# First expert layer: start on group 0's tokens alone, and run the other groups' norms, transposes, logits and choices inside its loop

### What does this kernel compute?

```python
def _layernorm(x, axis=-1, eps=1e-05):
    m = jnp.mean(x, axis=axis, keepdims=True)
    v = jnp.var(x, axis=axis, keepdims=True)
    return (x - m) / jnp.sqrt(v + eps)
...
    def _L1_conv_ref(x, w1, w2, w_enc, b_enc):
...
        h = jnp.maximum(y @ w1.T, 0.0)
        s = jax.nn.sigmoid(h @ w2.T)
        return x * s[:, :, None, None]
...
    def _L1_ffn_ref(x, gate_w, gate_b, w1, w2, w3):
...
        logits = jnp.einsum('bsd,de->bse', x, gate_w) + gate_b
        probs = jax.nn.softmax(logits, axis=-1)
        top_probs, top_idx = jax.lax.top_k(probs, 2)
        top_probs = top_probs / jnp.sum(top_probs, axis=-1, keepdims=True)
        dispatch = jnp.sum(jax.nn.one_hot(top_idx, n_experts, dtype=x.dtype) * top_probs[..., None], axis=-2)
        h1 = jnp.einsum('bsd,edh->bseh', x, w1)
        h2 = jnp.einsum('bsd,edh->bseh', x, w2)
        hidden = jax.nn.silu(h1) * h2
        expert_out = jnp.einsum('bseh,eho->bseo', hidden, w3)
        return jnp.einsum('bseo,bse->bso', expert_out, dispatch)
```

### What does the change do?

Only group 0 is gated, normalised, transposed and given its logits before the first expert. The statistics of groups 1 to 3 are begun on VectorE and finished on GpSimd, and their norms, transposes, copies and logits run on ScalarE and TensorE between the first ten experts of group 0. The choice is made in three parts (group 0; group 1; groups 2 and 3) of 8, 8 and 16 tiles instead of two of 16; the two weights are 0.5 ± 0.5·tanh of half the difference of the two best logits, so that Exp and the reciprocal go. A one-element Silu stands ahead of the layer. Each group's choice is stored with one DMA instead of four. The scaling of the next layer's weights (`prep_scalar`) moves from every second expert to the last eight of group 0.

```diff
@@ -1303,7 +1304,9 @@
             dve.tensor_scalar(hq[:, :], ps[0:C // 2, 2, 0:B], 0.0, None, ALU.max).then_inc(m["v_h"].sem, 1)
             prep_vector(dve)
             e1_weights_vector(dve)
-            for g in range(G):
+
+            def apply(g):
+
                 sl = slice(g * TG, (g + 1) * TG)
                 dve.wait_ge(*m["v_sb_ps"](g + 1))
                 gate = ps[:, GATE[g], 0:BG * C].rearrange("p (q rc) -> p q rc", q=QG)
@@ -1312,7 +1315,25 @@
                 xc = tok_tmp[g % 2][:, :, :]
                 vlink(dve.tensor_tensor(xc.rearrange("p (q h r) c -> p q h (r c)", h=2, r=2), u4, gate, ALU.mult))
                 dve.tensor_tensor(X[:, sl, :], X[:, sl, :], xc, ALU.add).then_inc(m["x3"].sem, 1)
-                ln_stats_of(dve, g, m["x3"], e1["var"])
+
+            apply(0)
+            dve.wait_ge(*m["x3"](1))
+            ln_stats(dve, 0, X[:, 0:TG, :], e1["var"])
+            apply(1)
+            apply(2)
+            dve.wait_ge(*e1["rstd"](1))
+            for t in range(TG // 2):
+                last = dve.tensor_scalar(U[:, t, :], X[:, t, :], rstd[:, t:t + 1], nmr[:, t:t + 1], ALU.mult, ALU.add)
+            last.then_inc(e1["fs"].sem, 1)
+            apply(3)
+            e1_bn(dve, 1)
+
+        def e1_bn(dve, g):
+
+            dve.wait_ge(*m["x3"](g + 1))
+            for t in range(g * TG, (g + 1) * TG):
+                last = dve.bn_stats(ST[:, t, :], X[:, t, :])
+            last.then_inc(e1["bn"].sem, 1)
...
-        GATE = (4, 5, 7, 2)
+        GATE = (4, 5, 7, 3)
...
+        def choose(dve, ch, k, step):
+
+            mm, ne = ch.mm, ch.ne
+            score, hot, placed = ch.space[k]
+            first, end = ch.tiles[k]
+            n = end - first
+            r = [x[:, first:end] for x in r8]
+            rv = bcm(rev[:, 0:ne], n)
+            if step == 0:
+                dve.wait_ge(*mm["lg_ps"](end // TG))
+                logits = ps[:, 6, first * ne:end * ne].rearrange("p (t e) -> p t e", e=ne)
+                if ch.scale is None:
+                    dve.tensor_tensor(score, logits, bcm(ch.bias, n), ALU.add).then_inc(mm["lg_in"].sem, 1)
+                    dve.wait_ge(*mm["lg_in"](k + 1))
...
+            if step == 1:
+                vlink(dve.tensor_reduce(r[0], score, X_AXIS, ALU.max))
+            if step == 2:
+                vlink(dve.tensor_tensor(score, score, bc(r[0], ne), ALU.subtract))
+            if step == 3:
+                vlink(dve.scalar_tensor_tensor(hot, score, 0.0, rv, ALU.is_equal, ALU.mult))
+            if step == 4:
+                vlink(dve.tensor_reduce(r[1], hot, X_AXIS, ALU.max))
+            if step == 5:
+                vlink(dve.tensor_tensor(hot, hot, bc(r[1], ne), ALU.is_equal))
+            if step == 6:
+                vlink(dve.scalar_tensor_tensor(score, hot, -1e30, score, ALU.mult, ALU.add))
+            if step == 7:
+                dve.tensor_reduce(r[2], score, X_AXIS, ALU.max).then_inc(mm["second"].sem, 1)
+                dve.wait_ge(*mm["second"](k + 1))
+            if step == 8:
+                vlink(dve.tensor_tensor(score, score, bc(r[2], ne), ALU.is_equal))
+            if step == 9:
+                vlink(dve.tensor_tensor(score, score, rv, ALU.mult))
+            if step == 10:
+                vlink(dve.tensor_reduce(r[5], score, X_AXIS, ALU.max))
+            if step == 11:
+                dve.wait_ge(*mm["tanh"](k + 1))
+                dve.tensor_scalar(r[6], r[3], 0.5, 0.5, ALU.mult, ALU.add)
+                dve.tensor_scalar(r[7], r[3], -0.5, 0.5, ALU.mult, ALU.add)
+                vlink(dve.tensor_tensor(score, score, bc(r[5], ne), ALU.is_equal))
+            if step == 12:
+                dve.tensor_tensor(hot, hot, bc(r[7], ne), ALU.mult)
+                vlink(dve.tensor_tensor(score, score, bc(r[6], ne), ALU.mult))
+            if step == 13:
+                for t in range(0, n, TG):
+                    out_, one, two = [x[:, t:t + TG, :].rearrange(order, r=2, i=4) for x, order in
+                                      ((placed, "p (r i) e -> p i r e"), (hot, "p (i r) e -> p i r e"), (score, "p (i r) e -> p i r e"))]
+                    last = dve.tensor_tensor(out_, one, two, ALU.add)
+                last.then_inc(mm["top"].sem, 1)
+        CHOICE_STEPS = 14
...
+        def choice_scalar(act, ch, k):
+
+            first, end = ch.tiles[k]
+            act.wait_ge(*ch.mm["second"](k + 1))
+            act.activation(r8[3][:, first:end], r8[2][:, first:end], ACT.Tanh, scale=0.5).then_inc(ch.mm["tanh"].sem, 1)
+
+        def choice_transpose(pe, ch, k, bank):
+
+            pe.wait_ge(*ch.mm["top"](k + 1))
+            first, end = ch.tiles[k]
+            flat, size = ch.space[k][2].rearrange("p t e -> p (t e)"), TG * ch.ne
+            for j in range((end - first) // TG):
+                last = pe.transpose(ps[0:size, bank, j * P:(j + 1) * P], flat[:, j * size:(j + 1) * size], ident[:, :])
+            last.then_inc(ch.mm["dt_ps"].sem, 1)
...
+        def choice_move(act, ch, k, bank):
+
+            first, end = [t // TG * P for t in ch.tiles[k]]
+            act.wait_ge(*ch.mm["dt_ps"](k + 1))
+            act.activation(disp_rows[0:TG * ch.ne, first:end], ps[0:TG * ch.ne, bank, 0:end - first], ACT.Copy).then_inc(ch.mm["dt"].sem, 1)
+
+        def choice_store(sp, ch, k):
+
+            sp.wait_ge(*ch.mm["dt"](k + 1))
+            first, end = [t // TG for t in ch.tiles[k]]
+            for g in range(first, end):
+                sp.dma_start(ch.rows[g].rearrange("(e q s) -> q e s", e=ch.ne, q=TG),
+                             disp_rows[0:TG * ch.ne, g * P:(g + 1) * P]).then_inc(ch.stored, 16)
+            sp.wait_ge(ch.stored, 16 * end)
 
...
@@ -1517,9 +1637,27 @@
                 last = dve.tensor_copy(gw_both[half(r), r, :], gw[half(r), :])
             last.then_inc(s_gw, 1)
 
+        def e1_pool_stats(pool, g):
+
+            sl = slice(g * TG, (g + 1) * TG)
+            st = ST[:, sl, :]
+            pool.wait_ge(*e1["bn"](g))
+            pool.tensor_tensor(mean2x[:, sl], st[:, :, 1], st[:, :, 4], ALU.add)
+            plink(pool.tensor_tensor(mean_diff[:, sl], st[:, :, 1], st[:, :, 4], ALU.subtract))
+            pool.tensor_tensor(m2_between[:, sl], mean_diff[:, sl], mean_diff[:, sl], ALU.mult)
+            plink(pool.tensor_tensor(m2_sum[:, sl], st[:, :, 2], st[:, :, 5], ALU.add))
+            pool.tensor_scalar(m2_between[:, sl], m2_between[:, sl], 0.25, 1e-5, ALU.mult, ALU.add)
+            plink(pool.tensor_scalar(m2_sum[:, sl], m2_sum[:, sl], 1.0 / C, None, ALU.mult))
+            pool.tensor_tensor(nmean[:, sl], mean2x[:, sl], neghalf[:, sl], ALU.mult)
+            plink(pool.tensor_tensor(vpe[:, sl], m2_sum[:, sl], m2_between[:, sl], ALU.add))
+            plink(pool.tensor_tensor(rstd[:, sl], vpe[:, sl], neghalf[:, sl], ALU.pow))
+            pool.tensor_tensor(nmr[:, sl], nmean[:, sl], rstd[:, sl], ALU.mult).then_inc(e1["rstd"].sem, 1)
+
         def e1_pool(pool):
 
-            ln_pool(pool, 1e-5, e1["var"], e1["rstd"])
+            ln_rstd(pool, 0, 1e-5, e1["var"], e1["rstd"])
+            for g in range(1, G):
+                e1_pool_stats(pool, g)
...
@@ -1638,33 +1776,26 @@
...
         E1_PAIRED = 10
+        E1_CHOICE_AT = {(0, 12): 1, (1, 10): 2}
...
-        E1_FIRST_OUT = {2: (0,), 3: (1,), 6: (2,), 7: (3,), 8: (4, 5), 9: (6, 7)}
-        E1_FIRST_W = {5: (0,), 6: (1,), 7: (2,), 8: (3, 4, 5), 9: (6, 7)}
+        E1_FIRST_OUT = {1: (0,), 2: (1,), 6: (2, 3), 7: (4, 5), 8: (6,), 9: (7,)}
+        E1_FIRST_W = {6: (0, 1), 7: (2, 3), 8: (4, 5), 9: (6,)}
...
@@ -1685,12 +1816,25 @@
 
             def early():
 
+                choose(dve, ch1, 0, 0)
+                e1_bn(dve, 2)
+                for step in range(1, 4):
+                    choose(dve, ch1, 0, step)
+                gate(0, 0)
+                for step in range(4, CHOICE_STEPS):
+                    choose(dve, ch1, 0, step)
+                gate(0, 1)
+                e1_bn(dve, 3)
                 for e in range(2, E1_PAIRED):
                     for x in E1_FIRST_W.get(e, ()):
                         weigh(0, x)
                     gate(0, e)
-                    if e >= 4:
-                        router_top2(dve, mm, route1, 1, E1, e - 4)
+                    for step in {5: (0, 1, 2), 6: (3, 4), 7: (5, 6), 8: (7, 8)}.get(e, ()):
+                        choose(dve, ch1, 1, step)
+                weigh(0, E1_PAIRED - 3)
+                choose(dve, ch1, 2, 0)
+                for step in (9, 10):
+                    choose(dve, ch1, 1, step)
...
-            router_logits(dve, mm, route1, 0, E1, b_gw[:, :], 6)
-            for step in range(2):
-                router_top2(dve, mm, route1, 0, E1, step)
-            router_logits(dve, mm, route1, 1, E1, b_gw[:, :], 7)
-            for step in range(2, 5):
-                router_top2(dve, mm, route1, 0, E1, step)
-            gate(0, 0)
-            for step in range(5, 9):
```

(200 more changed lines are left out.)

### What did one profiled run look like?

How to read it: one execution, slowest core, us unless ns; L and a number is a source line. 1 busy time by engine, 2 the same in 40 slices (tenths; PEclk the granted TensorE clock), 3 DMA queues, 4 the chain that set the end, 5 groups by cost and what they waited for, 6 DMA issues and landing times.

```text
span 638.8 us, 10423 instructions
## 1 busy us (share of the span) xinstructions
PE 575.5 (90%) x3570; PEld 306.4 (48%) x3570; DVE 401.3 (63%) x1157; ACT 315.1 (49%) x557; POOL 274.2 (43%) x354
## 2 busy tenths in 40 slices
PE   7888795797999999999999997998999999997883
PEld 6676532694223333333335667972333333467652
DVE  5644589576679776866867854743953333537466
ACT  3324665365334353353355646554555555337484
POOL 6600714160154366598696400720425242436263
PEclk9998797578999999999999998989999999999796
DMA  4720000030552443434420000025322232000001
GB/s 120 135 46 2 2 0 2 0 67 1 140 132 67 114 93 87 111 68 101 97 67 17 17 1 2 17 48 135 73 66 67 66 77 56 1 2 2 2 1 67
DMA packets 33045, 34.62 MB, mean 54 GB/s; under 512 B 11305, under 2 KB 20545, under 8 KB 32929
## 3 DMA queue, kind: packets, MB, share of 16 engines
q1 hardware_dynamic: 32992, 33.95, 23.0%
HBM read 32.50 MB, written 1.44 MB: 53 GB/s over the span
## 4 chain that ended last, share of the span: by engine, by line
PE 67%; DVE 17%; POOL 5%; ACT 4%; issue 4%; DMA 2%; SPq 1%; DVEq 0%; POOLq 0%; ACTq 0%
PE ps L2524 8%; PE ps L2514 8%; PE ps L1897 7%; PE ps L1838 7%; PE ps L1830 7%; PE ps L423 5%; PE ps L2624 3%; DVE ST L489 2%; PE ps L2260 2%; DMA disp_all<-disp_dram 2%; PE ps L765 2%; PE ps L2934 1%; POOL out_acc L1467 1%; PE ps L2236 1%; DVE tk L1091 1%
## 5 line engine op out<-in xcount | busy, mean ns | idle before, releaser
L1467 POOL TENSOR_TENSOR out_acc<-out_acc,tok_tmp 128x512 f32<-128x512 f32 x88 | 113.8, 1293 | 173.8 <-DVE tok_tmp L2417 90.5
L1770 ACT ACTIVATE act_pair<-ps 128x1024 f32<-128x1024 f32 x64 | 65.5, 1023 | 105.5 <-PE ps L1830 103.4
L1830 PE MATMUL ps<-tokP,w_raw 64*128 64x512 f32 x256 | 69.5, 620 | 3.3 <-ACT act_pair L1770 3.3
L1838 PE MATMUL ps<-tokP,w_raw 64*128 64x512 f32 x256 | 63.3, 607 | 1.6 <-DVE hid_four L1677 1.0
L2514 PE MATMUL ps<-tokP,w 64*128 64x512 f32 x256 | 63.8, 616 | 0.0
L1683 DVE TENSOR_TENSOR tok_tmp<-ps,disp_all 128x512 f32<-128x512 f32 x60 | 41.2, 689 | 32.3 <-PE ps L1897 22.7
L534 ACT ACTIVATE U<-X,nmr,rstd 128x64 f32<-128x64 f32 x120 | 41.8, 429 | 21.7 <-POOL nmr L512 17.2
L2417 DVE SCALAR_TENSOR_TENSOR tok_tmp<-ps,b,disp_all 128x512 f32<-128x512 f32 x28 | 21.0, 750 | 49.0 <-PE ps L2524 39.8
L423 PE MATMUL ps<-ones 128*128 128x128 f32 x328 | 49.0, 308 | 0.0
L2469 ACT ACTIVATE hid_four<-ps,b 128x1024 f32<-128x1024 f32 x32 | 33.9, 1111 | 29.5 <-PE ps L2514 29.5
L2469 ACT ACTIVATE tok_split<-ps,b 128x1024 f32<-128x1024 f32 x32 | 33.9, 1110 | 25.8 <-PE ps L2514 25.8
(11 more groups left out here) (471 smaller groups left out, 1030.9 us busy)
## 6 DMA issues: line engine op xcount, KB each, us to landing
disp_all<-disp_dram SPq DMA_DIRECT2D x44, 512.0 KB, 6.5
w_raw<-in_L_ffn_w SPq DMA_DIRECT2D x4, 512.0 KB, 9.4
disp_all<-disp_dram SPq DMA_DIRECT2D x4, 384.0 KB, 5.2
XIN<-in_x SPq DMA_DIRECT2D x4, 256.0 KB, 3.5
w_raw<-in_L_ffn_W SPq DMA_DIRECT2D x2, 512.0 KB, 6.1
out<-XIN SPq DMA_DIRECT2D x4, 256.0 KB, 2.2
fc_raw<-in_L_conv_upfc_w SPq DMA_DIRECT2D x1, 512.0 KB, 4.7
w<-in_L_ffn_w SPq DMA_DIRECT2D x1, 512.0 KB, 10.1
```

What stands on the lines that cost most here:

```text
L1467: pool.tensor_tensor(out_acc[i % 2][:, :], out_acc[i % 2][:, :], weighed[p % 2], ALU.add).then_inc(mm["acc"].sem, 1)
L1770: act.activation(act_pair[n % 2][:, :], ps[:, 0:2, :].rearrange("p r s -> p (r s)"), ACT.Silu).then_inc(mm["act"].sem, 1)
L1830: last = pe.matmul(ps[:, r, :], w12_raw[half(r), 0, e, :], tokP[half(r), i * CHUNK:(i + 1) * CHUNK], start=True, stop=True)
L1838: last = pe.matmul(ps[:, h2_bank(n) + r, :], w12_raw[half(r), 1, e, :], tokP[half(r), i * CHUNK:(i + 1) * CHUNK], start=True, stop=True)
```

### How long did it take before?

| | value |
|---|---|
| median of 3 runs | 643.63 us (638.95, 643.91, 643.63) |
| the profiled execution, its own time | 640.54 us |
| its span in the profile | 638.8 us |
| mean granted TensorE clock | 0.943 |
| busy share of the span | TensorE 90%, VectorE 63%, ScalarE 49%, GpSimd 43% |
| chain of work that ended last | TensorE 67%, VectorE 17%, GpSimd 5%, ScalarE 4% |

### What was expected?

Before the first expert the kernel was taken as bound by normalising, transposing and choosing all four groups. 15 us earlier less 4.5 us given back made about 10.5 us less: 633 us, range 627 to 640.

### What happened to the run time?

The kernel now needs 0.66% less time.

The changed kernel takes 636.50 us (median of 20 runs, 632.31 to 638.78); the kernel before, timed beside it, 641.35 us (median of 20, 635.11 to 644.59). The ratio is 0.9934 with a 95% interval of 0.9912 to 0.9955: by it the change is 4.2 us, or 0.66%, faster (the medians lie 4.85 us apart). The profiled execution took 636.09 us with a span of 634.3 us, 4.5 us under the span before; its mean granted clock is 0.942.

The account below looks back on a forecast made before the run.

Parts of the forecast that it names:

- The first Silu runs near 137, some 15 us earlier: Before the first expert: group 0's norms, half on VectorE, end near 133.5; transposes, copy and logits add about 3 us.
- The wait for the weights moves by 16 us and does not eat the gain: Group 0's choice ends near 143.5 instead of 158.98 and its weights land near 155, so the early start is kept.
- Transposes and logits of three groups cost 4.5 us in the early loop: Early loop of group 0, TensorE already busy 16.64 of 18.40 us: about 1.5 us a group given back.
- the other side that the forecast named: Ten early experts bound by ScalarE and VectorE, each Silu and product 1.5 us later, plus a falling clock: about 645 us.
- The choices on VectorE mostly fit beside it, with half a microsecond of new waits lost here and there: Early loop: ScalarE norms of 2.76 us a group and VectorE's choices mostly fit beside TensorE's work, losing half a microsecond.
- Whatever the loop gains at its start should reach the end: From 171.4 on TensorE is busy 35.19 of 36.60 us, so the gain at the loop's start should last.

### Why was the prediction right in its direction and too large in its size?

The prediction said 633 us, 10.5 us less, with a range of 627 to 640. The measured 636.5 us lies in the range, and the direction held; but the gain is 4.2 us, 0.66%, so "faster by over 1%", held likeliest at 0.79, did not come, and "within 1%" (0.15) did. That the time came as near as 3.5 us to the forecast is in part luck: the forecast starts from 643.63 us, and the kernel before, timed beside the changed one, took 641.35.

The main cause: the experts of the layer do start 12.9 us earlier, but TensorE gives back 5.2 us among the first ten experts, mostly for work moved into the loop, and 4.7 us at one place of group 1. There it stands idle for 2.38 us until VectorE has ended the third choice (that of groups 2 and 3), and then runs two groups of matmuls at a granted clock of 0.65. With those VectorE steps moved earlier, in part to where nine small products had stood, and TensorE's order unchanged, the loss at this place was 0.56 us and TensorE did not wait; the kernel took 630.35 us, a ratio to the kernel before of 0.9871 against 0.9934. With only the transposes and their copy moved four experts later, the loss was 1.2 us and the kernel took 632.77 us. The place shows the cause better than the kernel's time: of the 7.0 us between the spans of the first of these runs and of the changed kernel, 3.3 lie behind the layer, where the same code ran at another clock.

- *"The first Silu runs near 137, some 15 us earlier."* Right in its mechanism, 2 us too large: it runs at 138.02, 12.9 us earlier once the 0.92 us ahead of the change are taken off. Group 0's norms end at 132.74, and 5.28 us pass from there to the Silu: 1.74 until the transposes start, 2.36 for transposes, copy and logits (forecast about 3), and 1.18 for the first matmuls of the expert, which the forecast did not name. The 1.74 are filler: the transposes stand behind 20 filler matmuls that TensorE does in order at a granted clock of 0.54. The kernel before had 24 there, and its transposes too started 1.18 us behind the norms, so filler was already part of the path; the change cut it by less than the wait shrank. What it would cost to take it out, no run shows.

```profile
130.25 4.39 PE L424 MATMUL ps<-ones 128*128 128x128 f32 x20
134.48 0.60 PE L1964 MATMUL ps<-ident,U 128*128 128x128 f32 x4
```

- *The wait for the weights moves by 16 us and does not eat the gain.* Right: the first choice ends at 143.98 (forecast 143.5), and no weighing of group 0 waits for the transfer.
- *Transposes and logits of three groups cost 4.5 us in the early loop.* About right in size. From the first Silu to that of expert 10 TensorE's busy time grew from 28.32 us to 33.44, and the records of these matmuls add up to 5.18; its idle time stayed (3.76 and 3.80), so the other side that the forecast named, early experts held by ScalarE and VectorE at about 645 us, did not come. Issued twice, they cost 5.55 us more, 4.0 of it their own time and 1.6 a fall of the clock. That the loss of 5.2 agrees so well is partly luck, as other things cancel in it: the kernel before lost about 1.5 us there to a clock of 0.55 (153.03 to 156.25) behind a wait of 3.28 us, and the changed kernel has new waits. With one of these, 1.30 us for VectorE to read the last logits, put off by about one expert, the loss was 3.8 us (in a kernel that also had the choice steps earlier; these by themselves left it at 5.1).
- *"The choices on VectorE mostly fit beside it, with half a microsecond of new waits lost here and there."* This step failed, and the sum of the forecast left even the half microsecond out. It counted busy time, and by busy time the choices fit; but TensorE takes its transposes in program order, and a choice that ends late holds every matmul behind them. In one pair of experts VectorE had two products, two weighings and five choice steps, about 7 us of work in a TensorE period of 5.5. With the clock's fall that cost 4.7 us. A smaller wait of 1.31 us for the second choice, in group 0, makes most of another 1.8, offset elsewhere: from expert 10 of group 0 to expert 10 of group 1 the balance is 0.28.
- *Whatever the loop gains at its start should reach the end.* Within the layer after that place, yes: the lead of 3.72 us holds to its last Silu. Across the layers only to within a few microseconds: the stretch to the next expert layer, the same code, took 84.0 to 88.4 us in these executions. In the fastest and the slowest the granted clock differed: 1.00 and 0.66 over 10 us that start 45 us behind the last Silu.

The sum by the profiles: 0.9 ahead of the change, 12.9 − 5.2 − 0.3 − 4.7, which with all digits is 2.8, in the layer, 0.8 behind it, together the 4.5 us of span.

### What carries over to other kernels?

Ask of each piece moved into a pipelined loop not whether an engine has the time for it, but what its last step releases, and whether the engine that waits for it is the one that binds; put an in-order engine's wait as far behind the last step as the buffers allow. Compare the two kernels iteration by iteration: the lead per expert showed in one column the two places that took 10 of 13 us, where the shares of busy time showed nothing. When a wait becomes shorter, look whether the filler laid into it still ends before it does; here that is read from the trace alone.

### What did the runs show of the hardware?

**The same wait does not always cost the clock.** A 2.38 us wait of TensorE at the same place, without filler, was followed by a granted clock of 0.65 (225.36 to 230.24) in the changed kernel and of 1.00 (232.00 to 236.03) in the one with the transposes and logits of groups 1 to 3 issued twice. The Trainium skill, "TensorE: Matmul & The Clock Gate", Part 1, says that the gate passes either half or all of the clock, and that its watch over the engine runs freely and does not start anew with the kernel. The trace agrees with the first: the 0.65 is a mix, with 0.50 from 227.00 to 229.00 in the changed kernel. The second fits the two waits; no run here isolates it.

**A VectorE step can take two to four times its time beside a sum on GpSimd.** In the changed kernel a step of the third choice (L1439, two inputs of 128x256) took 0.95 us, and one of the same shape (L1446) 0.42. GpSimd was busy with a sum when the first began:

```profile
219.36 1.28 POOL L1585 TENSOR_TENSOR out_acc<-out_acc,tok_tmp 128x512 f32<-128x512 f32 x1
```

The step ends 0.28 us behind that sum. The Trainium skill, "SBUF — State Buffer", section on the two separate sides, says that a VectorE instruction with two SBUF inputs and a GpSimd instruction that reads SBUF exclude each other for a whole instruction. The trace agrees with that here, by 0.53 us. A step of the earlier choices (L1430) took 1.26 us beside a sum, at 164.49. But the same step took 0.29 at 140.74, while GpSimd ran an instruction on 128x8 elements with two inputs (L1653, 140.58 to 142.25): there the trace doesn't show it. No run tested it alone.
